# Early gathers from the raw node rows and a ring of 16 groups in a graph layer on one core

**Profiler page.** How to read it: one execution, slowest core, us unless ns; L and a number is a source line. 1 busy time by engine, 2 the same in 40 slices (tenths; PEclk the granted TensorE clock), 3 DMA queues, 4 the chain that set the end, 5 groups by cost and what they waited for, 6 DMA issues and landing times.

```text
span 1063.5 us, 22610 instructions
## 1 busy us (share of the span) xinstructions
PE 792.6 (75%) x5574; PEld 632.1 (59%) x5674; DVE 888.7 (84%) x2439; ACT 774.4 (73%) x3877; POOL 749.9 (71%) x811
## 2 busy tenths in 40 slices
PE   4557887877787777777777877777877777877774
PEld 4545776665565655655655655655665665665563
DVE  4656999888888888888888888888888888888885
ACT  2437997777777777777777777777777777777783
POOL 2177777777777777777777777777777777777750
PEclk9878999999999999999999999999999999999997
DMA  7675333333333333333333333333333333333210
GB/s 191 174 212 144 91 91 93 91 87 89 90 82 91 90 84 91 88 86 91 89 83 93 88 84 91 89 84 92 85 86 93 83 88 92 80 91 93 66 48 14
DMA packets 96810, 100.20 MB, mean 94 GB/s; under 512 B 43662, under 2 KB 71819, under 8 KB 96728
## 3 DMA queue, kind: packets, MB, share of 16 engines
q0 software_dynamic: 25120, 51.50, 19.1%
q1 hardware_dynamic: 65328, 44.90, 15.3%
q10 hardware_dynamic: 6328, 3.42, 1.2%
HBM read 88.12 MB, written 11.63 MB: 94 GB/s over the span
## 4 chain that ended last, share of the span: by engine, by line
POOL 65%; issue 22%; DVE 4%; SPq 3%; PE 3%; ACT 2%; DMA 1%; POOLq 0%; ACTq 0%; DVEq 0%
POOL a_src L544 65%; SPq L407 1%; DVE ps_h L379 1%; ACT junk L339 1%; SPq L417 1%; PE ps_h L774 1%; DMA dst_table<-tab_dst 1%; DVE tab_rest L963 1%; DVE tab_dst L969 0%; DVE cn L371 0%; PE ps_c L774 0%; DMA src_table<-tab_src 0%; DVE z L374 0%; DVE y L384 0%; PE ps_c L356 0%
## 5 line engine op out<-in xcount | busy, mean ns | idle before, releaser
L544 POOL DMA_INDIRECT a_src<-src_table,src_idx x782 | 742.9, 950 | 279.3 <-issue 279.0
L356 PE MATMUL ps_c<-a_src,ident 128*128 128x512 f32 x392 | 218.7, 640 | 180.1 <-DMA a_src<-src_table,src_idx 172.8
L339 ACT ACTIVATE junk<-ps_c 128x128 bf16<-128x128 f32 x784 | 206.1, 277 | 185.8 <-PE ps_c L848 185.6
L339 ACT ACTIVATE junk<-ps_h 128x128 bf16<-128x128 f32 x784 | 210.0, 306 | 22.2 <-ACT fin L689 17.4
L379 DVE SCALAR_TENSOR_TENSOR ps_h<-ps_h,rstd,beta_bc 128x128 f32<-128x128 f32 x784 | 220.6, 349 | 0.1
L366 PE MATMUL ps_h<-mid,z 128*128 128x128 f32 x1568 | 210.0, 278 | 7.8 <-DVE y L384 1.5
L366 PEld LDWEIGHTS ps_h<-mid,z 128*128 128x128 f32 x1568 | 210.1, 195 | 5.8
L867 PE MATMUL ps_o<-seg,y 128*128 128x64 f32 x1568 | 198.2, 270 | 4.6 <-DVE y L384 4.6
L867 PEld LDWEIGHTS ps_o<-seg,y 128*128 128x128 f32 x1568 | 192.5, 193 | 4.8 <-DVE y L384 4.8
L356 PEld LDWEIGHTS ps_c<-a_src,ident 128*128 128x128 f32 x392 | 59.2, 190 | 215.8 <-issue 177.2
L339 ACT ACTIVATION_READ_ACCUMULATOR junk<-ps_h 128x1 f32 x784 | 186.1, 238 | 0.0
(11 more groups left out here) (150 smaller groups left out, 623.1 us busy)
## 6 DMA issues: line engine op xcount, KB each, us to landing
dst_bc<-dst_dram SPq DMA_DIRECT2D x98, 252.0 KB
a_src<-src_table,src_idx POOLq DMA_INDIRECT x782
win<-dst_table SPq DMA_DIRECT2D x196, 31.5 KB
dst_table<-tab_dst SPq DMA_DIRECT2D x12, 384.0 KB, 2.9
src_table<-tab_src SPq DMA_DIRECT2D x12, 256.0 KB, 3.4
out<-fin ACTq DMA_DIRECT2D x23, 128.0 KB, 1.9
x_all<-in_x SPq DMA_DIRECT2D x3, 768.0 KB, 11.2
x_all<-in_x SPq DMA_DIRECT2D x1, 512.0 KB, 8.6
```

The source lines that it names most:

```text
L339: ins = nc.scalar.activation(junk[:, which, junk_buf, t, :], bank[:, t, :], ACT.Square, accum_out=sums[:, t:t + 1])
L356: nc.tensor.matmul(bank[:], ident[:], a_src[:, slot, :, :], start=True, stop=True)
L544: nc.gpsimd.indirect_dma_start(out=dest, out_offset=None, in_=table, in_offset=bass.IndirectOffsetOnAxis(ap=index, axis=0)).then_inc(done, 16)
```

**Old kernel.**

| | before |
|---|---|
| median of 3 runs | 1063.81 us (1062.59 to 1064.43) |
| profiled execution, own time | 1065.29 us |
| its span | 1063.5 us |
| busy PE / DVE / ACT / POOL | 792.6 / 888.7 / 774.4 / 749.9 us |
| chain that ended last | POOL a_src L544 65%, issue 22%, DVE 4%, SPq 3%, PE 3%, ACT 2% |
| granted TensorE clock, mean | 0.972 |
| HBM traffic | 88.12 MB read, 11.63 MB written |

**Task.**

```python
# x: 6250 x 128 f32; src, dst, edge_weight: 100000 edges, sorted by dst
ef = concatenate([x[src], x[dst]], axis=1)                 # 256 columns per edge
h = leaky_relu(layer_norm(ef @ w1 + b1, g1, be1), 0.2)     # w1: 256 x 128
h = leaky_relu(layer_norm(h @ w2 + b2, g2, be2), 0.2)      # w2: 128 x 128
h = h * edge_weight[:, None]
out = layernorm(x + segment_sum(h, dst, num_segments=6250))
```

**Modification.** The ring of gathered rows has 16 groups in place of 8: the other 8 lie in `x_all`, which holds x during the first stage. The rings of targets and windows stay at 8 (`KB`), and the loop body now covers 16 groups. The first 112 columns of `src` are loaded, cast, turned and copied out first, before the nodes. GpSimd then gathers ten groups (`NX`, 40 tiles) straight from `x` and goes on with `src_table` from group 10 once it is stored. For these ten groups TensorE turns each gathered tile, ScalarE copies the turned tiles to SBUF, and TensorE multiplies them with the upper half of W1. Around this, constants are written by VectorE in place of GpSimd, small loads go from the queues of GpSimd and SyncE to ScalarE's, the window starts are computed earlier in the first stage, and the first 8 windows are loaded once the first four batches of `dst_table` are stored. A further condition on the input (the targets of the first groups lie in those batches) chooses between the fast and the general path.

```diff
-K = 8
+K = 16
+KB = 8
+HALF = 8
+NX = 10
...
         b_dst = sb("b_dst", [P, T, 3 * C], BF16)
 
+        a_more = x_all[:, 0:(K - KB) * T, :].rearrange("p (k t) c -> p k t c", t=T)
+        xg_T = x_all[:, (K - KB) * T:(K - KB) * T + 2 * T, :].rearrange("p (b t) c -> p b (t c)", b=2)
+
+        def rows_of(slot):
+
+            return a_src[:, slot, :, :] if slot < KB else a_more[:, slot - KB, :, :]
+
         seg_wide = x_all[:, 4 * NB:4 * NB + 4 * T, :].rearrange("p (t n) c -> p t (n c)", n=4)
...
         def pe_source_rows(bank, slot):
-            nc.tensor.matmul(bank[:], ident[:], a_src[:, slot, :, :], start=True, stop=True)
+            nc.tensor.matmul(bank[:], ident[:], rows_of(slot), start=True, stop=True)
+
+        def pe_source_turn(slot):
+            for t in range(T):
+                mm = nc.tensor.transpose(ps_t[0][:, t * P:(t + 1) * P], rows_of(slot)[:, t, :], ident[:])
+            return mm
+
+        def pe_source_product(bank, b):
+            for t in range(T):
+                nc.tensor.matmul(bank[:, t, :], xg_T[:, b, t * P:(t + 1) * P], mid[:, W1S, :], start=(t == 0),
+                                 stop=True, skip_group_check=True)
 
...
         @block.sync
         def _(sp):
+            sp.dma_start(src_t[:, 0, :], src[0:BT * P].rearrange("(p e) -> p e", e=P)).then_inc(src0_in, 16)
             sp.dma_start(raw[:, W1S:W1D + 1, :], w1.rearrange("(h p) c -> p h c", p=P)).then_inc(w1_in, 16)
             for i, (a, b) in enumerate(zip(XL[:-1], XL[1:])):
                 b = min(b, NN - 1)
...
             def step(r, counts, turns):
                 for h in range(K // 2):
                     k0 = 2 * h
+                    s0 = k0 % KB
                     if not live(r, k0, 0):
                         return
-                    later = not isinstance(r, int) or r > 0
+                    later = not isinstance(r, int) or r > 0 or k0 >= KB
                     if later:
-                        sp.wait_ge(pick_ready[(k0 + 1) % J], counts[k0 // J - K // J])
-                    sp.dma_start(dst_bc[:, k0:k0 + 2, :].rearrange("p k e -> p (k e)"),
+                        sp.wait_ge(pick_ready[(k0 + 1) % J], counts[k0 // J - KB // J])
+                    sp.dma_start(dst_bc[:, s0:s0 + 2, :].rearrange("p k e -> p (k e)"),
                                  dst16_dram[bass.ds(r * (K * GE) + k0 * GE, 2 * GE)].partition_broadcast(GP)
-                                 ).then_inc(dstbc_in[h], 16)
+                                 ).then_inc(dstbc_in[s0 // 2], 16)
                     if later:
-
-                        sp.wait_ge(c_ready[(k0 + 1) % J], counts[k0 // J - K // J])
-                    elif h == 0:
+                        sp.wait_ge(c_ready[(k0 + 1) % J], counts[k0 // J - KB // J])
+                    if isinstance(r, int) and r == 0 and k0 == 0:
+                        sp.wait_ge(zero_out, 16 * zeros)
+                        for q in range(NB):
+                            sp.wait_ge(tab_out[q], 16)
+                    if isinstance(r, int) and r == 0 and k0 == KB:
                         table_stored()
                     for k in (k0, k0 + 1):
                         first = sp.value_load(base_i[0:1, bass.ds(r * K + (S + 1 + k), 1)], min_val=0,
                                               max_val=3 * (MARGIN + N - 1))
-                        sp.dma_start(win[:, k, :], dst_table[bass.ds(first, GP), :]).then_inc(win_in[h], 16)
+                        sp.dma_start(win[:, k % KB, :], dst_table[bass.ds(first, GP), :]).then_inc(win_in[s0 // 2], 16)
 
             def general():
...
             nc.gpsimd.memset(ew_t[:, IB - 1, :], 0.0).then_inc(zero_ok, 1)
-            pool.dma_start(raw[:, B1, :], b1.partition_broadcast(P)).then_inc(w_in, 16)
-            pool.dma_start(raw[:, W2, :], w2).then_inc(w_in, 16)
-            pool.dma_start(raw[:, B2, :], b2.partition_broadcast(P)).then_inc(w_in, 16)
             pool.wait_ge(ident_ok, 1)
             nc.gpsimd.affine_select(out=ident[:], in_=ident[:], compare_op=ALU.not_equal, fill=1.0, base=0,
...
-            nc.gpsimd.memset(ones_f[:], 1.0)
-            nc.gpsimd.memset(ones_bf[:], 1.0)
...
-            nc.gpsimd.memset(acc[:, MARGIN + NN * P:ACOLS], 0.0)
+            nc.gpsimd.iota(win_off[:], [[HOP, J]], base=-MARGIN, channel_multiplier=0,
+                           allow_small_or_imprecise_dtypes=True)
+            nc.gpsimd.iota(first_col[:], [[0, 1]], base=MARGIN - P, channel_multiplier=P,
+                           allow_small_or_imprecise_dtypes=True)
+            nc.gpsimd.iota(early_col[:], [[0, 1]], base=EARLY - 2 * ROWS, channel_multiplier=2 * ROWS,
+                           allow_small_or_imprecise_dtypes=True)
...
-            for q in range(NB):
-                pool.wait_ge(src_out[q], 16 * uses(q))
...
+            pool.wait_ge(early_out, 1)
+            for g in range(NX):
+                if g == KB:
+                    pool.wait_ge(node_T, NQ)
+                for t in range(T):
+                    at = g * T + t
+                    gather(rows_of(g)[:, t, :], x, src_idx[:, at:at + 1], gathered[g])
+            for q in range(NB):
+                pool.wait_ge(src_out[q], 16 * uses(q))
+
             def fast():
-                for g in range(G):
+                for g in range(NX, G):
                     k = g % K
...
                     for t in range(tiles(g)):
                         at = g * T + t
-                        gather(a_src[:, k, t, :], src_table, src_idx[:, at:at + 1], gathered[k])
+                        gather(rows_of(k)[:, t, :], src_table, src_idx[:, at:at + 1], gathered[k])
...
             full = E // SE
             act.dma_start(dst_s[0:full],
                           dst[0:full * SE].rearrange("(s k e) -> s k e", k=J, e=GE)).then_inc(dsts_in, 16)
+            act.wait_ge(src0_in, 16)
+            nc.scalar.copy(src_tf[:, 0, :], src_t[:, 0, :]).then_inc(src_cast, 1)
             if rest_e:
                 row = dst_s[full:full + 1].rearrange("s k e -> s (k e)")
                 act.dma_start(row[:, 0:rest_e], dst[full * SE:E].rearrange("(s e) -> s e", s=1)).then_inc(dsts_in, 16)
...
+            act.wait_ge(early_turned, 1)
+            nc.scalar.copy(src_idx[:, 0:BT], ps_cT[:, 0:BT]).then_inc(early_out, 1)
+            act.dma_start(raw[:, B1, :], b1.partition_broadcast(P)).then_inc(w_in, 16)
+            act.dma_start(raw[:, W2, :], w2).then_inc(w_in, 16)
+            act.dma_start(raw[:, B2, :], b2.partition_broadcast(P)).then_inc(w_in, 16)
+            act.dma_start(g1_col[:], g1.rearrange("(p o) -> p o", o=1)).then_inc(v_in, 16)
+            act.dma_start(be1_col[:], be1.rearrange("(p o) -> p o", o=1)).then_inc(v_in, 16)
+            act.dma_start(g2_col[:], g2.rearrange("(p o) -> p o", o=1)).then_inc(v_in, 16)
+            act.dma_start(g2_bc[:], g2.partition_broadcast(P)).then_inc(v_in, 16)
+            act.dma_start(be2_bc[:], be2.partition_broadcast(P)).then_inc(v_in, 16)
...
+                    if isinstance(r, int) and r * K + k < NX:
+                        act.wait_ge(x_turned, k + 1)
+                        if k >= 2:
+                            act.wait_ge(c_ready[(k - 2) % J], (k - 2) // J + 1)
+                        nc.scalar.copy(xg_T[:, k % 2, :], ps_t[0][:]).then_inc(x_copied, 1)
                     if live(r, k, 1):
...
             def turn_indices(q, tile_rows, cast, done):
 
                 pe.wait_ge(cast, done)
-                for half, (b0, b1_) in enumerate(HB):
+                for part, (b0, b1_) in enumerate(HB):
                     if q:
-                        pe.wait_ge(turn_out, 2 * (q - 1) + half + 1)
-                    bank = (ps_cT, ps_o)[half]
+                        pe.wait_ge(turn_out, 2 * (q - 1) + part + 1)
+                    else:
+                        b0 = max(b0, 1)
+                        pe.wait_ge((early_out, o_free)[part], 1)
+                    bank = (ps_cT, ps_o)[part]
...
             pe.wait_ge(ident_ok, 2)
+            pe.wait_ge(src_cast, 1)
+            nc.tensor.transpose(ps_cT[:, 0:BT], src_tf[:, 0, :], ident[0:BT, 0:BT]).then_inc(early_turned, 1)
             node_turn(0)
             node_turn(1)
             pe.wait_ge(centred, 1)
...
                 product(n, W1S, wide_banks[n % 4], True).then_inc(node_A, 1)
                 if n + 2 < NQ:
                     node_turn(n + 2)
+                if n == 4:
+                    pe.wait_ge(base_set, 1)
+                    pe.wait_ge(w2_signed, 1)
+                    nc.tensor.matmul(ps_o[:, 0:S + 1 + G], ones_f[0:S, :], base_diag[:], start=True, stop=True)
+                    nc.tensor.transpose(ps_o[0:GP, 2 * P:3 * P], node_row[:], ident[:])
+                    nc.tensor.matmul(ps_o[:, 3 * P:4 * P], be1_part[:], mid[:, W2, :], start=True,
+                                     stop=True).then_inc(base_ps, 1)
                 if n == 9:
-                    turn_indices(0, src_tf, src_cast, 1)
-                if n == NQ - 1:
-
```

(112 more changed lines are left out.)

152 lines of the change are left out of this document (66 added, 86 removed).

**Estimate beforehand.** GpSimd's issue of gathers was taken as the bound: starting 48.9 - 9 = 40 us earlier, less about 2 us for slowed gathers, with the drain unchanged, gave 1063.8 - 38 = 1026 us, 8 times in 10 between 1020 and 1037.

**After the run.** Run time went down by 1.8%.

The changed kernel takes 1044.66 us (median of 4 runs, 1041.51 to 1046.39) against 1063.51 us for the kernel before, measured beside it: a ratio of 0.982, 95% interval 0.9806 to 0.9833. It is faster by 19 us, half of the 38 us that were forecast, and outside the range of 1020 to 1037 us.

A forecast was written before the change was run, and what follows sets the result against it.

The forecast's parts named there:

- GpSimd's gathers bound the kernel before: On GpSimd: idle 41.24 us until the source table is stored, then 782 gathers without ring waits, 980 us, 1.255 us each.
- The first gather: On GpSimd: first gather at about 9 us instead of 48.92, after a small load, cast, turn and copy of its indices.
- A ring of 16 groups fills at 89 us: Between GpSimd and consumers: ring full after 64 gathers, 9 + 64 x 1.255 = 89 us, with the first group already consumed.
- The consumers can follow: On the engines using gathered rows: a group costs them about 4.35 us where GpSimd takes 5.0, read from VectorE's instruction counts.
- The drain behind the last gather: At the kernel's end: the pipeline's drain after the last gather, 1063.5 - 1028.9 = 34.6 us, stays unchanged.
- The extra turns, copies and products of ten groups: On the consumer engines: the early groups' added work falls on engines with slack; no time was added for it.
- The way to slower that was named: In the consumers' 16-group loop body: 5.2 us a group from 80 us, ending about 1100 us; slower had chance 0.04.

**Why the prediction was wrong.**

The forecast was 1026 us, between 1020 and 1037: GpSimd's gathers start some 40 us earlier, and the engines that work on the gathered rows (TensorE, ScalarE and VectorE, the consumers) keep up with them. Measured were 1044.7 us, against 1063.5 before.

The main cause of the smaller gain: the loop body of 16 groups on ScalarE. At each of its nine returns ScalarE stood still for about 5 us with no wait that the profile shows, and the step of all consumers there took 10.6 us in place of 6.5. The consumers were then hardly faster than GpSimd and never worked off the groups that lay ready when they began. With ScalarE alone back at bodies of 8 groups, and everything else of the change in place, the kernel took 1023.5 us in place of 1044.7, and the time behind the start of the last gather, the drain, was 34.5 us in place of 55.2.

Point by point:

- GpSimd's gathers bound the kernel before, at 1.255 us each from 48.9 to 1028.9 us: right. The 782 gathers ran at nearly the same pace after the change (1.260 us each from the first to the last), and the last one started at 989.4 us, 39.5 us earlier. The first gather was put at 9 us and came at 5.0; a wait of 3.4 us for the nodes' turns, which the forecast left out, and a few slow gathers (up to 1.67 us) took that back. With ScalarE at bodies of 8 and the gathers held back until the table was stored the kernel took 1063.3 us, so that the early start carried 40 of the 42 us gained.
- A ring of 16 groups fills at 89 us, and by then the first slot is free: right. GpSimd came to the first slot a second time at 91.2 us. In the changed kernel no wait of GpSimd for a slot was longer than the usual 0.3 us between two gathers; held to 8 groups ahead, with ScalarE at bodies of 8, it lost 25.95 us at one place and the kernel took 1048.3 us.
- The consumers can follow, at 4.35 us per group against GpSimd's 5.0: this is the step that failed. The figure came from 30 us of the kernel before, near the start of the groups, without node stores and without a return of the loop. Over 144 groups in the loop the consumers took 4.96 us per group (714.2 us from the 33rd to the 177th last VectorE operation of a group), and GpSimd needed 5.01 (four gathers of 1.254 us). The consumers began where they had begun before: the first group came out of VectorE at 96.5 us, where it was 96.9. So the 40 us could be won only by working off a backlog, 12 groups for which the gathers were issued when TensorE used the first at 74.0 us, and it was never worked off. TensorE waited 172.8 us for gathered rows before the change and not at all after it. With ScalarE at bodies of 8 they take 4.7 us per group (75.2 us for 16) until they have caught up, near 750 us, and then follow GpSimd at 5.0; so 4.35 was too low there too, but the slack that is left is enough.
- The drain behind the last gather stays at 34.6 us: wrong for the same reason. With the backlog left over it grew to 55.2 us, which is 20.6 us of the 39.5 us given back, and 39.5 - 20.6 = 18.9 us is what the span fell by.
- The extra turns, copies and products of ten groups fall on engines with slack: right. With them in place and ScalarE at bodies of 8 the kernel reached 1023.5 us, 2.5 us below the forecast.
- The way to slower that was named, a body of 16 groups that costs the consumers more, was the real mechanism with a price put too high: 5.2 us per group and 1100 us were feared, 4.96 us was measured. The chance of 0.04 was for a slower kernel; the forecast had no middle case between "no cost" and "all of the gain lost".

That ScalarE's long body makes the pause is shown by two changes of this body alone: halved in the changed kernel it takes the pause away, doubled in the kernel before it brings one. That it is the fetch of instructions is not seen directly and rests on four readings. The pauses have no semaphore behind them, and the second falls between an activation and the read of its accumulator. The packets of one instruction queue, 8 KB each, went from 22 to 74 and back to 27 with ScalarE at bodies of 8. ScalarE without any loop had no pause (1024.9 us), though the queue moved 52 packets, so that the count by itself is no sign of a pause. And the kernel before, with nothing changed but ScalarE's body doubled, showed the longer step (8.5 us against 6.2) and 70 packets, at an unchanged time of 1065.9 us. Both differences in packets, 74 - 27 and 70 - 22, come to about five packets or 43 KB for each of the nine returns, an estimate from these counts. A cost of the return that does not grow with the body is ruled out as the cause, since with bodies of 8 ScalarE returns twice as often; a small one may be there, as the step at such a return is 6.5 us and 5.9 without a loop. A longer body also works out more semaphore counts in registers at its return, and no run varied these alone; but nothing of that kind stands at the second pause. By the Trainium skill, page "Runtime: NRT & Kernel Launch", section "Instruction fetch mechanics", an engine other than TensorE holds 32 KiB of instructions in two pages that are refilled in sequence, and a taken branch to a target outside them forces a fetch before execution goes on. The pauses, the packets and the straight-line run agree with this; that ScalarE's body of 16 spans more than two pages was not measured, though the estimate of 43 KB fetched for each return would fit it. VectorE's body of 16 groups showed no such pause when ScalarE had no loop, and no run tells how near VectorE's body is to one.

The loop of the other engines has a price too. With TensorE's, VectorE's and SyncE's loops written out and ScalarE's left at 16 groups, the step of about 10.6 us stayed, but 16 groups took 77.4 us in place of 79.4 and the kernel 1028.0 us, 17 us less than the changed one. With the consumers as the limit, any of their costs counts in full, not only the one that the change brought in. TensorE's granted clock is not the cause: between 400 and 600 us it was 0.94 in the changed kernel, 0.95 in the one with ScalarE at bodies of 8, which took 21 us less, and 0.91 in the one with the others' loops written out, which took 17 us less.

Still open: why the kernel before, with ScalarE's body doubled, had the first pause (3.2 to 3.7 us) at each return but never the second, of 1.5 to 1.8 us, which is most of the difference between its step of 8.5 us and the 10.6 us; and which part of the others' loops costs the 2 us in 16 groups.

**What to carry to other kernels.**

When a change frees the engine that sets the pace, measure how fast the others can go over a whole period of their loop, with its return and its rare work, and not over its best stretch: here a slack read as 0.65 us per group was 0.05. A longer loop body can make an engine stand still at each return, here for 5 us, and this stays hidden while another engine is slower: in the kernel before, ScalarE's doubled body left the time at 1065.9 us. In a kernel like this one each engine's body can be chosen for itself, since only semaphore counts tie them together. An early start of the producer pays only as far as the ring lets it run ahead and the consumers can work off the backlog.

**What the runs showed of the hardware that was not expected.**

- ScalarE with a loop body of 16 groups (some 320 instructions that the profile counts as work, by 793 in 200 us or 40 groups) paused about 3.5 and 1.6 us after each return; with 8 groups it did not. On entering and on leaving the loop there was no pause.
- The same code in a straight line (196 groups) ran without such pauses: 2.2 us of unexplained waits ahead of its squares in all, where the loop had 47.4.
- GpSimd's indirect gathers of 128 rows kept 1.25 us each in nearly every stretch, also from 5 to 25 us, where transfers held 0.83 of the DMA engines' time. It is not so everywhere: from 65 to 74 us, in a stretch with a share of 0.86, six gathers in a row were busy for 1.06 to 1.46 us in place of 0.95, and no run tells why.
- The early gathers delayed the first stage: the source table's last store was issued at 48.4 us with them and at 44.6 us with the same gathers held back.
